# A routed expert layer on one core: row buffers released at their last read instead of after the scatter

## What was changed

The load of tile i into the row buffer of tile i-6 no longer waits until the scatters of tile i-6 have landed. It waits until tile i-6 has been transposed (`xt_ps`) and its gates found (`row_gates`). The output buffers `ys` keep their own wait on the scatters, in `weigh_y`.

```diff
@@ load_tile
                 if i >= RING:
-                    sp.wait_ge(tile_out[b], i // RING * 16 * Q)
+                    sp.wait_ge(s["xt_ps"], i - RING + 1)
+                    sp.wait_ge(s["row_gates"], i - RING + 1)
                 sp.dma_start(xt[:, b, :, :], xs[bass.ds(r, W), :].rearrange("(p q) r -> p q r", q=Q)
                              ).then_inc(tile_in[b], 16)
```

## The computation

```python
x = x + gnn(layernorm(x), adj, W, a)          # scores, masked softmax, attention @ h
# experts, on xf = layernorm(x).reshape(8192, 128)
gate_logits = xf @ Wg + bg
top_w, top_i = jax.lax.top_k(gate_logits, 2)
top_w = jax.nn.softmax(top_w, axis=-1)
w_dense = jnp.sum(jax.nn.one_hot(top_i, 8) * top_w[..., None], axis=1)
for e in range(8):
    h = jax.nn.gelu(xf @ W1[e] + b1[e], approximate=False)
    out = out + w_dense[:, e:e + 1] * (h @ W2[e] + b2[e])
x = x + out
```

## Baseline

| what | value |
|---|---|
| time, median of 3 runs | 522.92 us (521.53 to 523.22) |
| profiled execution | 523.54 us, span 521.8 us |
| TensorE busy in the span | 410.5 us (79%) |
| VectorE | 385.9 us (74%) |
| ScalarE | 345.5 us (66%) |
| GpSimd | 345.0 us (66%) |
| 156 scatters to expert_out (GpSimd) | 188.8 us busy, mean 1,210 ns, 69.0 us idle before them |
| row load, from issue to landing | 3.7 us (median of 39) |

### Its profile

How to read it: one execution, slowest core, us unless ns; L and a number is a source line. 1 busy time by engine, 2 the same in 40 slices (tenths; PEclk the granted TensorE clock), 3 DMA queues, 4 the chain that set the end, 5 groups by cost and what they waited for, 6 DMA issues and landing times.

```text
span 521.8 us, 9449 instructions
## 1 busy us (share of the span) xinstructions
PE 410.5 (79%) x2320; PEld 336.6 (65%) x2320; DVE 385.9 (74%) x1408; ACT 345.5 (66%) x737; POOL 345.0 (66%) x346
## 2 busy tenths in 40 slices
PE   1788899989999617977998989899999999993000
PEld 1567677878788516865886878787878777872000
DVE  3388988888987834874886878788878787881392
ACT  1577788878878326856887878788878788850000
POOL 3274677777777777775776776767767676787100
PEclk9998999999999956997999999999999999998555
DMA  7642255545349674537787666666666666630699
GB/s 234 212 153 65 77 141 141 143 131 147 117 120 169 108 253 180 196 145 259 269 281 256 234 244 238 235 215 225 236 215 236 225 238 225 231 135 2 253 406 307
DMA packets 66886, 102.98 MB, mean 197 GB/s; under 512 B 9111, under 2 KB 45637, under 8 KB 65808
## 3 DMA queue, kind: packets, MB, share of 16 engines
q1 hardware_dynamic: 33392, 37.99, 25.0%
q10 hardware_dynamic: 24352, 47.19, 24.8%
q0 software_dynamic: 9088, 17.20, 10.5%
HBM read 35.96 MB, written 27.32 MB: 121 GB/s over the span
## 4 chain that ended last, share of the span: by engine, by line
POOL 27%; issue 25%; DMA 15%; PE 11%; DVE 9%; ACT 7%; ACTq 2%; POOLq 1%; SPq 1%; DVEq 0%
POOL expert_out L446 15%; POOL routed_rows L430 12%; DMA Wstage<-routed_rows 5%; DMA expert_out<-Wstage,out_row 4%; DMA W2hl<-expert_out 4%; PE bank L496 3%; PE bank L518 3%; ACT relu_sb L712 2%; ACT Wstage L789 2%; PE bank L509 2%; DMA X<-in_x_dram 1%; DVE relu_sb L930 1%; ACT pT L728 1%; DVE gTh L1177 1%; ACT h_sb L703 1%
## 5 line engine op out<-in xcount | busy, mean ns | idle before, releaser
L446 POOL DMA_INDIRECT expert_out<-Wstage,out_row x156 | 188.8, 1210 | 69.0 <-issue 53.0
L430 POOL DMA_INDIRECT routed_rows<-X,slot x128 | 126.9, 992 | 38.9 <-issue 37.4
L789 ACT ACTIVATE Wstage<-bank,bT 128x512 f32<-128x512 f32 x156 | 105.1, 687 | 5.1 <-PE bank L617 4.2
L1179 DVE TENSOR_TENSOR gTl<-Wstage,gTh 128x1024 fp32r<-128x1024 f32 x78 | 95.6, 1225 | 2.7
L774 ACT ACTIVATE Wstage<-Wstage 128x128 f32<-128x128 f32 x156 | 64.3, 484 | 33.6 <-DMA Wstage<-routed_rows 33.4
L1177 DVE CAST gTh<-Wstage 128x1024 fp32r<-128x1024 f32 x78 | 59.0, 756 | 19.8 <-ACT Wstage L789 19.8
L615 PE MATMUL bank<-xTh,W1now 128*128 128x512 f32 x156 | 66.7, 428 | 0.0
L634 PE MATMUL bank<-gTh,W2now 128*128 128x512 f32 x156 | 64.9, 416 | 0.0
L617 PE MATMUL bank<-xTh,W1now 128*128 128x512 f32 x156 | 62.9, 403 | 0.0
L616 PE MATMUL bank<-xTl,W1now 128*128 128x512 f32 x156 | 62.7, 402 | 0.0
L636 PE MATMUL bank<-gTh,W2now 128*128 128x512 f32 x156 | 61.5, 394 | 0.0
(11 more groups left out here) (161 smaller groups left out, 828.0 us busy)
## 6 DMA issues: line engine op xcount, KB each, us to landing
W1now<-W1hl ACTq DMA_DIRECT2D x37, 512.0 KB, 3.0
W2now<-W2hl ACTq DMA_DIRECT2D x37, 512.0 KB, 3.5
Wstage<-routed_rows SPq DMA_DIRECT2D x39, 268.0 KB, 3.7
adj_sb<-in_adj_dram SPq DMA_DIRECT2D x32, 256.0 KB
Wstage<-in_L_ffn_W_dram ACTq DMA_DIRECT2D x16, 256.0 KB, 4.1
W1hl<-expert_out SPq DMA_DIRECT2D x4, 1024.0 KB, 7.7
W2hl<-expert_out SPq DMA_DIRECT2D x4, 1024.0 KB, 16.0
out_dram<-X ACTq DMA_DIRECT2D x8, 512.0 KB, 7.3
```

Of the source, the lines that this page charges most:

```text
L430: pool.indirect_dma_start(xs, bass.IndirectOffsetOnAxis(ap=slot[:, n, k:k + 1], axis=0), X[:, n, :], None).then_inc(rows_sent[0 if g < GA ...
L446: pool.indirect_dma_start(ytok, bass.IndirectOffsetOnAxis(ap=out_row[:, b, q:q + 1], axis=0), ys[:, i % YRING, q, :], None, bounds_check=S ...
L789: nc.scalar.activation(g_sb[:, c, :], U[c][:], ACT.Gelu, bias=bT[:, bass.ds(e * C + c, 1)]).then_inc(s["gelu_done"], 1)
L1179: dve.tensor_tensor(gTl[:, b, c, :], g_sb[:, c, :], gTh[:, b, c, :].bitcast(F32), ALU.subtract).then_inc(s["g_lo"], 1)
```

## On the chip

Run time went down by 3.2%.

The changed kernel takes 506.07 us (median of 3 runs, 505.37 to 506.25) against 522.92 us: a ratio of 0.9681, with a 95% interval of 0.9651 to 0.9712, so 16.85 us less.

A forecast was written before the change was run, and what follows sets the result against it. TensorE was taken to set the expert stage's pace, with GpSimd bounding the gain; both allowed 15 to 16 us, less about 1.5 us for remaining waits. So 522.9 minus 14 gave 509 us, range 504 to 515.

The forecast's parts named there:

- TensorE sets the pace: Expert stage from about 190 us: TensorE sets the pace, GpSimd follows closely; TensorE loses nearly all 15.6 us of row waits.
- Why a load could be late: Row buffers: free only after four scatters land; the change allows loads over a step earlier, for tile 6 some 20 us.
- GpSimd as the bound of the gain: GpSimd from 227.69 us: 188.8 us scatters plus 52.7 us between end at 469.2 us against 485.2, 16.0 us less.
- The sum of TensorE's waits: TensorE in the expert stage: 15.6 us in nine places, 6.5 us first; last transposes from 474.45 to about 460 us.
- about 1.5 us for waits that would stay or return: Taken off the gain, since the multiply into the output buffers still waits for the scatter three tiles earlier.
- The way to the slower side: Denser traffic and VectorE work stretch 156 scatters by 0.12 us, 19 us in all, to about 526 us; slower 0.02.

## Afterwards

### Why the prediction was right, and what was off in it

The prediction was 509 us, with 504 to 515 us as its range and 0.93 for faster; 506.07 us was measured.

**TensorE sets the pace: right.** The prediction said that TensorE sets the pace of the expert stage and loses 15.6 us waiting for rows whose load had itself waited for the scatters of the tile six before. That is the main cause of the gain. With the row buffers released at their last read TensorE's row waits from 225 us on went from 15.6 us to none, its step became an even 6.43 us, and its last transposes came 18.19 us earlier; GpSimd's last scatter came 18.20 us and the end of the span 18.2 us earlier. With the new release for tiles 6 to 11 alone these waits fell by 6.2 us and the span by 6.7 us; with it from tile 12 on alone they fell by 11.8 us and the span by 11.6 us (516.93 and 513.08 us).

**Why a load could be late: right, and stronger than it was put.** The old wait closed a loop: scaled result, GpSimd's queue, four scatters and their landing, row load, normalisation, and only then the transposes of the tile that takes the buffer. With six buffers the loop has 14.3 us, since a tile's scaling starts about 5.0 us into a step and the transposes that need its buffer come three steps of 6.43 us after that step began. At tile 12 it took 16.7 us (tile 6 scaled at 264.75 us, tile 12 transposed at 281.43 us) and the step grew by 2.3 us; after the first long wait such steps came every few tiles, 0.35 to 2.3 us longer. With five buffers it set the pace: 10.2 us a step and 639.15 us. With five buffers and the release at the last read the kernel took 505.14 us. Releasing at the scaling of the tile, just ahead of its scatter, gave 505.16 us with loads that start over a step later than in the changed kernel; so the whole loss sat behind the scaling, and between the last read and the scaling the point of the release is free.

**GpSimd as the bound of the gain: the step that was wrong.** The prediction took GpSimd's scatters (188.8 us) and the idle time between them (52.7 us) as fixed, so that its queue could end no earlier than 469.2 us and the gain stop at the 16.0 us in which it waited for VectorE. The last scatter ended at 467.0 us: the 156 scatters took 185.6 us, 1,190 in place of 1,210 ns each, with 54.3 us between them, and began 0.29 us earlier. More tellingly, the queue was no bound at all. In the changed kernel GpSimd's first scatter starts 8.23 us behind the scaling of its tile; while it is behind it works a tile off in 5.63 us on the mean, where TensorE brings one every 6.43 us, and from tile 9 on it starts 0.85 or 1.86 us behind the scaling. At 5.63 us a tile the 39 tiles from 227.40 us on would be done near 447 us, by an estimate from that mean. In every six-buffer kernel the last scatter therefore starts 9.76 to 9.78 us behind TensorE's last transposes, whenever the stage ends: 484.22 behind 474.45 us before, 466.02 behind 456.26 us after, 477.44 behind 467.67 us with the new release for tiles 6 to 11 alone, 472.49 behind 462.72 us with it from tile 12 on alone, 464.57 behind 454.79 us with the release at the scaling. GpSimd's waits were a consequence of TensorE's: with the new release for tiles 6 to 11 alone they fell by 2.5 us where the span fell by 6.7 us. That the supposed bound of 16.0 us lay so near TensorE's 15.6 us is luck; it kept the forecast in its range. A chain of waits that runs along GpSimd's queue to the end, as that of the changed kernel does, is no proof that this queue sets the time.

**The sum of TensorE's waits: undersized.** The prediction took the 15.6 us, less about 1.5 us for waits that would stay or return, and put TensorE's last transposes at about 460 us; they came at 456.26 us. Two terms were missing and one was wrong. The first missing one is the slower clock behind the longest wait: after 6.46 us of idle TensorE the granted clock from 235 to 245 us was 0.66 on the mean, part of it at the 1.2 GHz level, and the step took 8.13 us; without the wait it was 1.00, 2.4 GHz, and 6.43 us. That is 1.70 us that stand in no row of waits. With the new release from tile 12 on alone the wait was 3.83 us, and the step behind it still took 7.95 us. The Trainium skill, "TensorE: Matmul & The Clock Gate", section "What's actually happening", says that a gate in front of the array passes only part of the clock pulses when the engine has not been busy; the trace agrees with that, by those numbers. The second is 1.9 us, most of it 0.13 to 0.22 us that each step with a wait took beyond its recorded wait. Against these, TensorE came to tile 5 0.97 us later in the trace of the changed kernel (15.6 + 1.7 + 1.9 - 1.0 is the 18.2 us). The term that was wrong is the 1.5 us: the multiply into the output buffers still waits for the scatter three tiles earlier, and no wait for it shows.

**The way to the slower side: did not come.** It needed every scatter to grow by 0.12 us in denser traffic. The traffic did grow denser, from 229 to 298 GB/s between 215 and 265 us, and yet a scatter became 0.02 us shorter.

Not settled: with the new release for tiles 6 to 11 alone the kernel gained 5.8 us, with it from tile 12 on alone 9.6 us, 15.4 us together, where the whole change gave 16.85 us in its own comparison. The intervals of the two parts are about 5 us wide, and they take in the difference.

### What to carry to other kernels

Release a ring buffer at its last read, not when everything that came from it has left the chip. To find a late release, follow the chain around the ring once (last read, what the release waits for, load, first use) and hold its length against the time that the ring gives it: where the two are nearly equal, small waits appear every few tiles, no engine looks idle, and one buffer less multiplies them. When several engines' waits vanish together, see which engine follows which: here GpSimd had room to catch up (5.63 us a tile against TensorE's 6.43 us) and ended 9.8 us behind TensorE in every variant, so only TensorE's waits could be added up as the gain, with the slower clock behind a long one on top.

### What the runs showed of the hardware

How long GpSimd is busy with a scatter depends on when it starts beside VectorE's work. Timeline of GpSimd and of VectorE in the kernel after, around 278 us:

```profile
275.01 1.06 POOL L447 DMA_INDIRECT expert_out<-Wstage,out_row  x1 [0.31 <-issue]
276.38 0.98 POOL L447 DMA_INDIRECT expert_out<-Wstage,out_row  x1 [0.30 <-issue]
278.03 1.97 POOL L447 DMA_INDIRECT expert_out<-Wstage,out_row  x1 [0.67 <-issue]
```

```profile
275.26 1.22 DVE L1180 TENSOR_TENSOR gTl<-Wstage,gTh 128x1024 fp32r<-128x1024 f32 x1
...
277.10 0.78 DVE L1178 CAST gTh<-Wstage 128x1024 fp32r<-128x1024 f32 x1
277.91 1.23 DVE L1180 TENSOR_TENSOR gTl<-Wstage,gTh 128x1024 fp32r<-128x1024 f32 x1
```

The instruction at L1180 is a subtraction with both inputs in SBUF. Three scatters meet it in three ways. The one at 275.01 us began 0.25 us ahead of it and took 1.06 us. The one at 276.38 us began 0.10 us before its end and took 0.98 us. The one at 278.03 us began 0.12 us into it and took 1.97 us, to 0.86 us behind its end.

The whole trace goes by this pattern. Of the 156 scatters 71 began while such a subtraction ran, and every one of them ended 0.84 to 0.89 us behind the subtraction's end, so that they took from 0.98 us, begun near its end, to 1.98 us, begun at its start. The 39 that began 0.24 to 0.26 us ahead of one took 1.06 to 1.08 us. In the trace of the kernel before, 63 scatters began inside such a subtraction and ended 0.84 to 0.89 us behind it. The subtraction itself took 1.22 or 1.23 us each time, whichever of the two began first.

The Trainium skill, "SBUF — State Buffer", section "SBUF: two separate sides", describes a pair of ports shared by GpSimd and VectorE: the instruction that starts first, on VectorE's side one in a two-port mode or one with two SBUF inputs, has the pair until it ends, and the other is blocked. On GpSimd's side the traces agree: a scatter that starts second ends a fixed time behind the subtraction. On VectorE's side they do not show it: a subtraction that starts second, as that at 275.26 us, is not longer. No run here took either of the two away, so that the ports are the cause is not shown.
